# The first two q,k products in plain fp32, and a new order of steps, in a fused attention and expert layer

**Profiler page.** How to read it: one execution, slowest core, us unless ns; L and a number is a source line. 1 busy time by engine, 2 the same in 40 slices (tenths; PEclk the granted TensorE clock), 3 DMA queues, 4 the chain that set the end, 5 groups by cost and what they waited for, 6 DMA issues and landing times.

```text
span 181.5 us, 4825 instructions
## 1 busy us (share of the span) xinstructions
PE 166.9 (92%) x1952; PEld 138.3 (76%) x1952; DVE 119.4 (66%) x319; ACT 71.4 (39%) x147; POOL 75.9 (42%) x88
## 2 busy tenths in 40 slices
PE   0288799999997999999999999999999999999993
PEld 0176698888875878698888988888787788889892
DVE  1799869999999989899796886311808236212210
ACT  2427998715976932601710371025160240000000
POOL 6024730199239417439977852891180200000000
PEclk9999999999999999999999999999999999999999
DMA  5999700000002020020020100010000000000001
GB/s 199 272 415 418 289 4 2 0 2 0 0 4 60 4 60 1 4 60 4 0 61 4 58 5 0 4 58 0 4 4 0 4 0 4 4 0 0 36 22 58
DMA packets 3764, 9.61 MB, mean 53 GB/s; under 512 B 448, under 2 KB 848, under 8 KB 3616
## 3 DMA queue, kind: packets, MB, share of 16 engines
q1 hardware_dynamic: 3456, 8.93, 13.1%
q0 software_dynamic: 144, 0.33, 1.2%
q10 hardware_dynamic: 144, 0.07, 0.2%
HBM read 8.27 MB, written 1.05 MB: 51 GB/s over the span
## 4 chain that ended last, share of the span: by engine, by line
PE 85%; DVE 8%; DMA 3%; ACT 1%; issue 1%; SPq 0%; ACTq 0%
PE bank L651 38%; PE bank L824 15%; PE bank L838 8%; PE bank L835 4%; PE bank L806 3%; DMA work<-x 3%; PE bank L798 2%; PE bank L767 2%; PE bank L815 2%; PE bank L747 2%; PE bank L734 2%; PE bank L736 2%; PE bank L781 1%; DVE xnT L910 1%; DVE stats L890 1%; PE bank L675 1%
## 5 line engine op out<-in xcount | busy, mean ns | idle before, releaser
L824 PE MATMUL bank<-down,mid 128*128 128x256 f32 x128 | 28.9, 380 | 0.0
L824 PEld LDWEIGHTS bank<-down,mid 128*128 128x128 f32 x128 | 24.7, 196 | 2.3
L651 PE MATMUL bank<-xnT,up_p 128*128 128x512 f32 x96 | 25.3, 402 | 0.0
L651 PE MATMUL bank<-xnT,gate_p 128*128 128x512 f32 x96 | 25.1, 400 | 0.0
L651 PE MATMUL bank<-early_p,xnT 128*128 128x512 f32 (+1 forms) x96 | 21.3, 372 | 4.0 <-DVE early_p L959 2.7
L1053 DVE TENSOR_TENSOR mid<-sil,bank 128x512 f32<-128x512 f32 x16 | 10.8, 683 | 18.5 <-PE bank L651 18.1
L651 PEld LDWEIGHTS bank<-early_p,xnT 128*128 128x128 f32 x96 | 16.2, 203 | 6.7 <-DVE early_p L959 3.1
L547 ACT ACTIVATE sil<-bank 128x512 f32<-128x512 f32 x16 | 9.6, 598 | 28.0 <-PE bank L651 22.0
L651 PEld LDWEIGHTS bank<-xnT,gate_p 128*128 128x128 f32 x96 | 17.6, 188 | 3.7
L651 PEld LDWEIGHTS bank<-xnT,up_p 128*128 128x128 f32 x96 | 17.5, 188 | 3.7
L386 POOL TENSOR_TENSOR qz<-phi,zt 128x256 f32<-128x256 f32 x8 | 7.5, 940 | 22.5 <-DVE zt L1061 22.5
(11 more groups left out here) (139 smaller groups left out, 305.0 us busy)
## 6 DMA issues: line engine op xcount, KB each, us to landing
work<-x SPq DMA_DIRECT2D x4, 256.0 KB, 5.9
prob<-w_gu SPq DMA_DIRECT2D x2, 512.0 KB, 9.9
mid<-w_gu SPq DMA_DIRECT2D x2, 512.0 KB, 10.9
down<-w_down SPq DMA_DIRECT2D x1, 1024.0 KB, 13.3
phi<-x SPq DMA_DIRECT2D x4, 256.0 KB, 2.6
out<-phi SPq DMA_DIRECT2D x4, 256.0 KB, 2.0
early<-w_vr SPq DMA_DIRECT2D x1, 528.0 KB, 7.9
early<-w_qk SPq DMA_DIRECT2D x1, 512.0 KB, 3.9
```

Of the source, the lines that this page charges most:

```text
L651: mm = t_.matmul(out_, lhs(a), rhs(b), start=i == 0, stop=i == n - 1)
L824: mm = t_.matmul(place("down", g)[:, 0:HID], mid[:, m, group_cols(g, HT)], down[:, m, :], start=m == 0, stop=m == MC - 1)
```

**Starting point.**

| what | value |
|---|---|
| device time, median of 3 | 183.42 us (183.38 to 183.81) |
| the profiled execution's own time | 183.69 us |
| its span in the profile | 181.5 us |
| TensorE busy (PE) | 166.9 us, 92% |
| VectorE busy (DVE) | 119.4 us, 66% |
| VectorE busy between 45 and 60 us | 14.65 of 15.00 us |
| ScalarE (ACT), GpSimd (POOL) busy | 71.4 us, 75.9 us |
| granted TensorE clock | 1.00 |

**Task.**

```python
xn = layernorm(x)                       # 1024 x 256
# attention: q, k with rotary positions and elu + 1; beta from a sigmoid, clipped
q, k, v = split(xn @ Wq), split(xn @ Wk), split(xn @ Wv)
S = S * beta_t + phi_k[:, None] * v[None, :]      # a scan over the tokens
z = z * beta_t + phi_k
y = (phi_q @ S) / (sum(phi_q * z) + EPS)
attn = y @ Wo + bo
# experts: the best 8 of 64 pairs of the best 8 + 8 of 64 + 64 keys
scores, indices = product_key_top8(xn @ W_q, keys)
ew = silu(xn . down_embed[indices]) * softmax(scores)
experts = ew @ up_embed[indices]
mlp = silu(xn @ gate_w) * (xn @ up_w) @ down_w
out = x + attn + mlp + experts
```

**Patch.** The products q,k of tiles 0 and 1 are made in plain fp32, with the weights as they landed and a plain fp32 copy of the transposed x of groups 0 and 1 (one copy on ScalarE, one on VectorE). The statistics of the last four groups of x are computed in one batch. The front's order is a list now, in which v products stand between transposes and each v product waits for its own pair of groups. `ORDER_TEXT` has another order, and each part of an attention chunk has a list of steps of its own (transposes `T_AT`, scores `S_AT`, mask and state `M_AT`, outputs `Y_AT`, denominators `Z_AT`, `D_AT`, `W_AT`). PSUM banks in the front are given out by age.

```diff
-ORDER_TEXT = """r0 k3 t0 g0 r1 h0 t1 u0 g1 u1 g2 h1 g3 u2 h2 g4 k4 u3 u4 g5 u5 h3 g6 g7 k5 u6 u7 k6 d0 d1 d2 p0 g8 o0 p1 k7 o1
-p2 d3 p3 o2 g9 o3 u8 h4 g10 g11 u9 h5 u10 h6 h7 g12 u11 u12 g13 g14 g15 u13 u14 u15 p4 d4 p5 d5 o4 p6 d6 p7 o5 o6 d7 o7"""
+FRONT_TEXT = "x0 x1 k0 k1 x2 x3 v0 v1 x4 x5 x6 v2 v3 x7 v4 v5 k2 v6 v7"
+ORDER_TEXT = """k3 r0 r1 t0 g0 t1 u0 u1 g1 h0 h1 g2 u2 h2 g3 g4 u3 u4 g5 u5 g6 k4 k5 g7 u6 u7 k6 d0 h3 d1 d2 d3 g8 p0 g9 u8 g10
+u9 g11 u10 p1 o0 u11 g12 p2 o1 p3 u12 h4 o2 k7 g13 g14 h5 u13 u14 g15 u15 h6 o3 h7 p4 d4 p5 d5 o4 d6 d7 o5 p6 p7 o6 o7"""
-T_AT = (16, 20, 25, 29, 37, 47, 51, 58)
+BLOCKS = ((0,), (1,), (2, 3))
+T_AT = (16, 20, 25, 30, 38, 49, 54, 63)
+S_AT = (17, 22, 29, 32, 40, 51, 56, 66)
+M_AT = (18, 24, 29, 34, 40, 53, 56, 66)
+Y_AT = (21, 26, 31, 35, 48, 54, 62, 67)
...
+        x_plain = phi[:, NT - 1, :].rearrange("p (k n) -> p k n", k=KC)
...
             def v_and_z(t):
                 if t == 0:
                     pe.wait_ge(S["vr_w_lo"], 1)
-                    pe.wait_ge(S["xnT_lo"], NG)
+                pe.wait_ge(S["xnT_lo"], 2 * (t // 2) + 2)
...
             def queries_keys(t):
-                if t == 0:
+                wait_place_free(pe, "qk", t)
+                if t < 2:
+                    pe.wait_ge(S["qk_in"], 16)
+                    for g in range(2):
+                        pe.wait_ge(S[f"x_plain{g}"], 1)
+                    for k in range(KC):
+                        mm = t_.matmul(place("qk", t)[:], x_plain[:, k, t * P:(t + 1) * P], early_w(WQK)[:, k, :], start=k == 0, stop=k == KC - 1)
+                    mm.then_inc(S["qk_done"], 1)
+                    return
+                if t == 2:
                     pe.wait_ge(S["qk_w_lo"], 1)
...
+            def plain_x(g):
+                dve.wait_ge(S["xnT_done"], g + 1)
+                v.tensor_copy(x_plain[:, :, group_cols(g)], place("xT", g)[:, 0:2 * P].rearrange("p (k n) -> p k n", k=KC)).then_inc(S[f"x_plain{g}"], 1)
...
             normalise(1)
+            plain_x(1)
             moments(1)
             xnT_lo(0)
+            early_lo(dve, v)
+            variances(1)
+            scales(1)
             xnT_lo(1)
-            variances(1)
-            early_lo()
+            normalise(3)
             moments(2)
-            scales(1)
+            moments(3)
             variances(2)
-            normalise(3)
             scales(2)
-            moments(3)
-            vr_lo()
+            vr_lo(dve, v)
             xnT_lo(2)
```

More of the change, by code:

```diff
@@ L48 @@
 PASSES = ((HI, HI), (HI, LO), (LO, HI))
-FRONT = 3
-ORDER_TEXT = """r0 k3 t0 g0 r1 h0 t1 u0 g1 u1 g2 h1 g3 u2 h2 g4 k4 u3 u4 g5 u5 h3 g6 g7 k5 u6 u7 k6 d0 d1 d2 p0 g8 o0 p1 k7 o1
-p2 d3 p3 o2 g9 o3 u8 h4 g10 g11 u9 h5 u10 h6 h7 g12 u11 u12 g13 g14 g15 u13 u14 u15 p4 d4 p5 d5 o4 p6 d6 p7 o5 o6 d7 o7"""
-KINDS = {"k": "qk", "h": "h", "g": "gate", "u": "up", "r": "queries", "t": "routing", "p": "pT", "d": "down", "o": "last"}
+FRONT_TEXT = "x0 x1 k0 k1 x2 x3 v0 v1 x4 x5 x6 v2 v3 x7 v4 v5 k2 v6 v7"
@@ L54 @@
+ORDER_TEXT = """k3 r0 r1 t0 g0 t1 u0 u1 g1 h0 h1 g2 u2 h2 g3 g4 u3 u4 g5 u5 g6 k4 k5 g7 u6 u7 k6 d0 h3 d1 d2 d3 g8 p0 g9 u8 g10
+u9 g11 u10 p1 o0 u11 g12 p2 o1 p3 u12 h4 o2 k7 g13 g14 h5 u13 u14 g15 u15 h6 o3 h7 p4 d4 p5 d5 o4 d6 d7 o5 p6 p7 o6 o7"""
+KINDS = {"k": "qk", "h": "h", "g": "gate", "u": "up", "r": "queries", "t": "routing", "p": "pT", "d": "down", "o": "last", "x": "xT", "v": "v"}
 ORDER = [(KINDS[w[0]], int(w[1:])) for w in ORDER_TEXT.split()]
-Z_AT = (10, 12, 22, 26, 33, 40, 49, 55)
@@ L56 @@
-T_AT = (16, 20, 25, 29, 37, 47, 51, 58)
-MANY_BANKS = 15
-AT = dict(best0=3, best1=9, best_at0=4, best_at1=9, best_pairs=9, mark_pairs=10, indices=12, match_x=20, sums=20, rank_y=(15, 25, 27, 29), prob_mask=(25, 29, 30, 34, 37, 38, 42, 43), pair_sums=5, exponents=5, weigh=15, count_x=22, scale_xw=29, prob=(29, 32, 33, 34, 38, 46, 47, 54), bias=(21, 28, 47, 49), window=18, gate_decay=1, beta_T=3, scan=2, decay_T=4, dec=3, keep=5, scale0=0, scale1=10, gu2_hi=1, gu3_hi=4, gu2_lo=11, gu3_lo=7, feature3=14)
@@ L59 @@
[L59 to L71, removed]
+FRONT = [(KINDS[w[0]], int(w[1:])) for w in FRONT_TEXT.split()]
+BLOCKS = ((0,), (1,), (2, 3))
+BLOCK_OF = {T: b for b, Ts in enumerate(BLOCKS) for T in Ts}
@@ new lines @@
+Z_AT = (9, 14, 22, 26, 30, 44, 50, 60)
+T_AT = (16, 20, 25, 30, 38, 49, 54, 63)
+S_AT = (17, 22, 29, 32, 40, 51, 56, 66)
+M_AT = (18, 24, 29, 34, 40, 53, 56, 66)
+Y_AT = (21, 26, 31, 35, 48, 54, 62, 67)
+D_AT = (5, 13, 23, 27, 35, 43, 52, 61)
+W_AT = (13, 17, 24, 28, 36, 47, 53, 62)
+MANY_BANKS = 12
+AT = dict(best0=4, best1=5, best_at0=7, best_at1=7, best_pairs=7, mark_pairs=8, indices=13, match_x=22, sums=23, rank_y=(15, 25, 27, 35), prob_mask=(26, 30, 32, 36, 40, 46, 47, 49), pair_sums=2, exponents=14, weigh=19, count_x=21, scale_xw=25, prob=(27, 31, 32, 40, 47, 55, 59, 61), bias=(19, 31, 54, 69), window=17, gate_decay=2, beta_T=5, scan=3, decay_T=6, dec=6, keep=5, scale0=1, scale1=1, gu2_hi=5, gu3_hi=8, gu2_lo=3, gu3_lo=7, feature3=13)
@@ L74, in bank_table @@
+LAG = dict(rope=1, mlp=0, feat=4)
 def bank_table():
     used, bank_of, was = {}, {}, {}
-    for what, b in early_places():
-        bank_of[what], was[what], used[b] = b, used.get(b), what
[L79 to L85, removed]
+    age = {b: b - 100 for b in range(8)}
+    for n, what in enumerate(FRONT + ORDER):
+        m = n - len(FRONT)
+        allowed = (0, 1, 2) if m >= MANY_BANKS else (0, 1, 2, 3, 4, 5, 6) if m >= 0 else range(8)
+        b = min(allowed, key=lambda b: age[b])
+        age[b] = n
+        bank_of[what], was[what], used[b] = b, used.get(b), what
+        if m < MANY_BANKS:
@@ L90 @@
 BANK_OF, WAS_IN, LAST_EARLY = bank_table()
-BANK7 = [what for n in range(len(ORDER)) for what in [("Z", c) for c in range(NT) if Z_AT[c] == n] + [("U", c) for c in range(NT) if T_AT[c] + 2 == n]]
+BANK7 = [what for n in range(len(ORDER)) for what in [("Z", c) for c in range(NT) if Z_AT[c] == n] + [("U", c) for c in range(NT) if S_AT[c] == n]]
 CONST_PARTS = [("ident", P), ("xno", NXI * TOPK), ("chunkcol", NT), ("parity", 2), ("key32", NKEY), ("rank1", TOPK), ("causal", P),
@@ L239, in build @@
             bg_in bo_in ue_in wo_in x_again0 x_again1 x_again2 x_again3 v_zero ones_ready stat_ready aggr_ready std_in
-            std_ready rstd_ready shift_ready xn_even xn_odd xnT_done xnT_hi xnT_lo qk_w_hi qk_w_lo vr_w_hi vr_w_lo gu_hi gu0_lo gu1_lo gu2_lo gu3_lo
+            std_ready rstd_ready shift_ready xn0 xn1 xn2 xn3 xn4 xn5 xn6 xn7 x_plain0 x_plain1 xnT_done xnT_hi xnT_lo qk_w_hi qk_w_lo vr_w_hi vr_w_lo gu0_hi gu1_hi gu2_hi gu3_hi gu0_lo gu1_lo gu2_lo gu3_lo
             qr_done qrT_ready route_done route_ready z_ready zb_ready zexp_ready zden_ready zrec_ready beta_ready
@@ L256, in group_cols, with chunks @@
             return slice(T * 2 * P + j, (T + 1) * 2 * P - 1 + j, 2)
[L258 to L262, removed]
+        def chunks(places, n):
+            return [c for c, at in enumerate(places) if at == n]
         def place(kind, i):
@@ L272, in wait_read @@
             if kind == "xT":
+                if j < 2:
+                    eng.wait_ge(S[f"x_plain{j}"], 1)
                 eng.wait_ge(S["xnT_lo"], j + 1)
@@ L315, in split_weights, with early_lo, vr_lo, embed_lo @@
         def split_weights(eng, ops, w):
-            eng.wait_ge(S["gu_hi"], w + 1)
+            eng.wait_ge(S[f"gu{w}_hi"], 1)
             ops.tensor_tensor(gate_up(w, LO), stage(w), gate_up(w, HI).bitcast(F32), ALU.subtract).then_inc(S[f"gu{w}_lo"], 1)
+        def early_lo(eng, ops):
+            eng.wait_ge(S["qk_w_hi"], 1)
+            at = slice(early_at(WQK), early_at(WVG))
+            ops.tensor_tensor(early_p[:, LO, at], early[:, at], early_p[:, HI, at].bitcast(F32), ALU.subtract).then_inc(S["qk_w_lo"], 1)
+        def vr_lo(eng, ops):
+            eng.wait_ge(S["vr_w_hi"], 1)
+            at = slice(early_at(WVG), early_at(KEYS))
+            ops.tensor_tensor(early_p[:, LO, at], early[:, at], early_p[:, HI, at].bitcast(F32), ALU.subtract).then_inc(S["vr_w_lo"], 1)
+        def embed_lo(eng, ops):
+            eng.wait_ge(S["deT_hi"], 1)
+            ops.tensor_tensor(deT[:, LO], de_sb, deT[:, HI].bitcast(F32), ALU.subtract).then_inc(S["deT_lo"], 1)
         @block.sync
@@ L449, in _ @@
             weights_hi()
+            split_weights(pool, g, 0)
             rotate(0)
-            split_weights(pool, g, 0)
             rotate(1)
@@ L460, in _ @@
                     split_weights(pool, g, 2)
[L461 to L467, removed]
+                for c in chunks(W_AT, n):
+                    query_scale(c)
+                for c in chunks(D_AT, n):
+                    query_dot(c)
+                for c in chunks(T_AT, n - 1):
+                    if 2 <= c + 1 < NT:
                         key_scale(c + 1)
@@ L490, in _, with root @@
             a.dma_start(ident, consts[:, 0:P]).then_inc(S["ident_in"], 16)
-            def root(T):
-                act.wait_ge(S["std_in"], T + 1)
```

(160 more changed lines are left out.)

**Predicted.** TensorE, busy 92% of the span, was taken to bound the kernel. From 183.42 us, 1.1 us in the front and 0.5 us in the middle were subtracted, giving 181.8 us, between 180.0 and 183.5 us.

**Outcome.** Slower: a run takes 1.1% more time than it did.

The change made the kernel slower: 186.17 us (median of 13 runs, 184.08 to 188.05) against 183.50 us (median of 13, 183.18 to 183.99), a ratio of 1.0107 with a 95% interval of 1.0082 to 1.0131. The profiled execution took 186.36 us, with a span of 184.4 us and a mean granted TensorE clock of 0.991, where 1.000 is the full rate. Of the 13 runs only one kept a mean clock of 1.000, and it took 184.08 us; ten had 0.991, two 0.982. The medians are of all runs, while the ratio leaves out the two runs at 0.982, which count as slow.

The account below looks back on a forecast made before the run.

Parts of the forecast that it names:

- TensorE bounds the kernel: Whole kernel: TensorE is busy 92% of the span and hardly waits after about 20 us; its idle time and work move the end.
- the 2.7 us that the first q,k product waited: Front: the first q,k product's wait for the low part of its weights, 2.7 us, which the change removes.
- the first q,k product starts near 7.5 us instead of 9.74: Front: transposes end at 7.03 us; with a copy on each of two engines this product starts 2.2 us earlier.
- the plain products cost 1.3 us more together: Front, first two q,k products: plain ones take an estimated 3.65 and 2.86 us, against 2.93 and 2.30 us before.
- 2.2 us less 1.3 us stay as a gain: Front: the 2.2 us earlier start gives back some 1.3 us in longer products; with 0.2 us more, 1.1 us gained.
- the v products between the transposes fill gaps: Front: gaps filled, short waits expected at the first v product and the seventh transpose; counted as 0.2 us more gain.
- the new spacing takes away half of a 1.1 us wait in the middle: Middle: wider spacing of scores, mask and outputs halves chunk 0's outputs' wait for masked scores, a gain of 0.5 us.
- The rival that was named: From 25 to 80 us: TensorE waits for misordered VectorE two or three times, 1.1 us each: 184.5 us; slower had chance 0.13.

**Why the prediction was wrong.**

Forecast was 181.8 us, 180.0 to 183.5; the kernel took 186.17 us against 183.50, slower instead of faster.

The main cause is the front's new order together with banks given out by age: the seventh transpose and the third v product got the PSUM banks (the buffers that TensorE's products are written to) of the first two q,k products and had to wait until rope, the rotary step on VectorE, had read them. With the front's banks alone chosen otherwise the kernel took 183.48 us, 0.9991 of the kernel before (0.9970 to 1.0012), where the change took 1.0107. In the profiled execution of the change the third v product started 2.0 us later than in that of the kernel with the other banks; the clock then fell to 0.50 for some 3 us, and the stretch behind took 1.0 us more. That the idle time brought the clock down is argued from these two executions and not shown by itself. How waits and clock share the loss in other runs is less sure: of the 13 runs the only one whose mean clock stayed at 1.000 took 184.08 us.

The waits were as long as they were because rope came late. GpSimd's split of the first gate weights, which the change put ahead of GpSimd's first rotation, ran beside VectorE's normalisation of group 5, and this took 2.27 instead of 0.40 us. With the split alone put back, and the banks as in the change, the kernel took 184.41 us (ratio 1.0022, 1.0002 to 1.0042), and the third v product still waited 1.41 us for rope. So either edit alone removes most of the loss, and their intervals overlap; with both the ratio was 0.9975 (0.9958 to 0.9991).

Point by point:

- That TensorE bounds the kernel, so that its idle time and its work move the end: right behind the front, where the rest took 152.4 us with the change and 152.7 before. In the front it failed: the chain that ended last in the kernel before runs over the load of x, VectorE and ScalarE and holds no step of TensorE until the first v product at 19.89 us, so the 2.7 us that the first q,k product waited were not on the path.
- That the first q,k product starts near 7.5 us instead of 9.74: right, it started at 7.66.
- That the plain products cost 1.3 us more together, an estimated 6.51 against 5.23 us: in the change's profiled execution they took 5.91 us, 0.7 more. In other executions the same two products took from 5.17 us (banks by hand) to 3.75 + 3.12 = 6.87 us (put alone into the kernel before), so the estimate was of the right size, and one execution does not decide it.
- That 2.2 us less 1.3 us stay as a gain: this step failed. The early product was spent waiting at the next step that VectorE releases. Put into the kernel before alone, the plain products made it slower, 184.56 us (ratio 1.0089, 1.0053 to 1.0125): the plain copy waits for the transposes and holds VectorE's next statistics back (7.46 us instead of 6.80). Taken out of the change, with the banks chosen by hand, they made no difference that can be told (ratio 0.9984, 0.9967 to 1.0002, and 0.9991 with them).
- That the v products between the transposes fill gaps, at the price of short waits at the first v product and the seventh transpose, counted as 0.2 us gained: this is the term that turned the sign. The waits were 1.42 and 0.85 us there, 0.54 us at the sixth transpose and 1.77 us at the third v product, 4.6 us together, and the front came out 3.1 us longer. The prediction looked at what each step reads and not at whose bank it writes to, though the diff gives the banks out by age.
- One exchanged pair of lines on GpSimd, its split ahead of its first rotation, was passed over; the prediction has no term for it.
- That the new spacing takes away half of a 1.1 us wait in the middle, 0.5 us: of that wait nothing is left, but three others of 0.2 to 0.5 us came, and the span behind the front shrank by 0.3 us, a little over half of what was counted.
- The rival that was named, VectorE with an order that no longer fits, at 184.5 us, had the right engine but was sought in the middle. With the old front and the new list a wait of 0.94 us of that kind did show there, and that kernel took 184.94 us.

What the batched statistics do by themselves was not tried.

**What to carry to other kernels.**

When steps of the pacing engine are moved ahead, list for each the reader of the buffer that it overwrites, and that reader's place in its own engine's queue: the buffer written longest ago may be the last to be read. An earlier start pays only if the steps behind it can come earlier too, so follow the chain to what releases the third and fourth step. And a copy that has to wait, put into the queue of the engine that sets that stage, delays all that stands behind it, however short it is.

**What the runs showed of the hardware.**

VectorE's normalisation, which reads and writes SBUF alone, waited for a GpSimd step on SBUF tensors to end: 2.27 us where it began 0.3 us behind the 2.38 us split, 2.28 us in the kernel with the banks by hand, where it did so too, and 0.40 us where the split was put back. In both it ended 0.15 us behind the split (17.89 against 17.74 us, 18.06 against 17.91). The Trainium skill, page "Advanced Engine Details and Errata", section "Mode Summary", says that VectorE's second SBUF port is shared with GpSimd, and that GpSimd's instructions and VectorE's two-port ones interfere or block each other; the trace agrees in that one such step held up one of VectorE's by 1.9 us; whether this normalisation is a two-port one, no run here shows.

With the change TensorE's clock fell to 0.50 for some 3 us in the profiled execution, after TensorE had been busy 3.42 of the 8 us from 14 to 22 us; with the banks by hand TensorE was busy 4.96 of the same 8 us and the clock stayed at 1.00. The Trainium skill, page "TensorE: Matmul & The Clock Gate", section "What's actually happening", says that activity releases the clock from its lower level of 1.2 GHz; the trace agrees with that level, 0.50, and TensorE, busy all along from 22 us, had 1.00 again from 26 us on. At the start the column does not tell the rate at which TensorE worked: in the change's execution it shows 1.00 up to 22 us, but the weight loads of the plain products start 0.85 us apart from 8.65 to 12.06 us, and the last one 0.49 us behind. In the kernel before the first six-pass product took 2.93 us and one at 29.65 us 1.64 in the same view.
